# Expert rows weighted at their eviction and summed by accumulating fetches, in an attention and mixture-of-experts block

### What does this kernel compute?

```python
x = _layernorm(x + _L0_attn_ref(x, Wq, Wk, Wv, Wo, gate))
# feed-forward, T = 2048 tokens, E = 8 experts, K = 2 per token, F = 176, FS = 352
scores = jax.nn.softmax(x @ gate_weight.T)
topk_w, topk_idx = jax.lax.top_k(scores, K)
topk_w = topk_w / (jnp.sum(topk_w, axis=-1, keepdims=True) + 1e-20)
cw = zeros((T, E)).at[arange(T)[:, None], topk_idx].add(topk_w)
g = silu(einsum('th,efh->tef', x, w_gate)) * einsum('th,efh->tef', x, w_up)
expert_out = einsum('tef,ehf->teh', g, w_down)
y = einsum('te,teh->th', cw, expert_out)
y = y + (silu(x @ sw_gate.T) * (x @ sw_up.T)) @ sw_down.T
out = _layernorm(x + y)
```

### What does the change do?

The share of every slot is now made with the index of every slot: the one-hot matrix that gives a slot its token number gets two more column blocks, the share's f16 high part and its remainder, and one matmul of three times the width gives index and both parts. ScalarE scales the tile's rows by that share when it evicts them. The fetches are indirect DMAs with `compute_op=ALU.add` straight into `x_sb`; the second of a token tile waits for the first. VectorE's weighted adds are gone and the statistics come four steps after the first fetch. The seven weight transfers move from ScalarE's list to SyncE's, most of them earlier, and many stages of the timetable get other positions.

```diff
-WEIGHT_LOADS = {('w_load', 0): (12, 7), ('w_load', 1): (12, 7), ('w_load', 2): (13, 0), ('w_load', 3): (14, 0), ('w_load', 4): (14, 7), ('w_load', 5): (14, 11), ('w_load', 6): (15, 11)}
+LOADS_AT = {5: (0,), 6: (1,), 7: (2,), 8: (3,), 14: (4, 5), 15: (6,)}
-CHUNKS_AT = (-3, -2, -2, -2, -1, 0, 0, 1, 3, 9, 10, 12)
-DOWN_AT = {0: (3, 4, 5, 6), 1: (8, 10, 12, 13), 2: (15, 16, 18, 19), 3: (21, 24, 32, 33)}
+CHUNKS_AT = (-3, -3, -2, -2, -1, 0, 0, 1, 4, 10, 12, 14)
+DOWN_AT = {0: (1, 2, 4, 5), 1: (7, 10, 14, 15), 2: (17, 18, 19, 20), 3: (21, 33, 36, 40)}
 FETCH_AT = range(33, 33 + NT - TILES)
-COMBINE_LAG = 2
+SECOND_LAG = 2
+STATS_LAG = 4
...
         if k == NR:
-            order += [("fetch_first", n) for n in range(NT - TILES, NT)]
-        for lag, kind in ((0, "fetch"), (COMBINE_LAG, "combine")):
+            order += [("add_first", n) for n in range(NT - TILES, NT)]
+        for lag, kind in ((0, "add0"), (SECOND_LAG, "add1"), (STATS_LAG, "stats")):
             order += [(kind, n) for n, at in enumerate(FETCH_AT) if at + lag == k]
...
-                        ins = nc.tensor.matmul(g[:, 0:M], lo_hot[24 * b + k], hi_hot[:, M * k:M * (k + 1)], start=(k == 0), stop=(k == K - 1))
+                        ins = nc.tensor.matmul(g[:, 0:3 * M], lo_hot[24 * b + k], hi_hot[:, 3 * M * k:3 * M * (k + 1)],
+                                               start=(k == 0), stop=(k == K - 1))
...
-                nc.scalar.activation(y_sb[j % YRING], ps_y, ACT.Copy, scale=1.0 / WSCALE).then_inc(yt_taken, 1)
+                if j in FIRST_TILE:
+                    after_turn(act, ("idx", round_of(j)))
+                nc.scalar.activation(y_sb[j % YRING], ps_y, ACT.Identity, scale=share_sb[:, j:j + 1], bias=zero_sb[:, 0:1]).then_inc(yt_taken, 1)
...
-            def fetch(n, k, upto):
+            def add_rows(n, k, upto):
 
                 if n in (0, NT - TILES):
                     for ring in range(YRING):
                         pool.wait_ge(y_stored[ring], 16 * stored_tiles(ring, upto))
+                if k == 0:
+                    pool.wait_ge(y_taken, n + 1)
+                else:
+                    pool.wait_ge(rows_added[n % OUT_RING][0], 16 * (n // OUT_RING + 1))
                 if n >= OUT_RING:
-                    pool.wait_ge(combined, n - OUT_RING + 1)
-                nc.gpsimd.indirect_dma_start(fetched[n % OUT_RING][k], None, y_rows[0:upto * P, :],
-                                             bass.IndirectOffsetOnAxis(ap=slot_sb[:, k, n:n + 1], axis=0))\
-                    .then_inc(rows_fetched[n % OUT_RING][k], 16)
+                    pool.wait_ge(rows_added[n % OUT_RING][k], 16 * (n // OUT_RING))
+                nc.gpsimd.indirect_dma_start(x_sb[:, n, :], None, y_rows[0:upto * P, :],
+                                             bass.IndirectOffsetOnAxis(ap=slot_sb[:, k, n:n + 1], axis=0), compute_op=ALU.add)\
+                    .then_inc(rows_added[n % OUT_RING][k], 16)
...
                 elif kind == "idx":
-                    ins = nc.vector.tensor_copy(idx_sb[:, FIRST_TILE[b]:FIRST_TILE[b] + TILE_BOUND[b]], g[:, 0:TILE_BOUND[b]])
+                    M, at = TILE_BOUND[b], slice(FIRST_TILE[b], FIRST_TILE[b] + TILE_BOUND[b])
+                    nc.vector.tensor_copy(idx_sb[:, at], g[:, 0:M])
+                    link(nc.vector.tensor_scalar(w_tmp[:, 0:M], g[:, M:2 * M], 1.0 / WSCALE ** 2, None, ALU.mult))
+                    ins = nc.vector.scalar_tensor_tensor(out=share_sb[:, at], in0=g[:, 2 * M:3 * M], scalar=1.0 / WSCALE ** 2,
+                                                         in1=w_tmp[:, 0:M], op0=ALU.mult, op1=ALU.add)
...
-                link(nc.vector.tensor_tensor(hot, small(r, 1).unsqueeze(2).broadcast_to([P, 2 * M, K]),
-                                             tile_no[:, 0:K].unsqueeze(1).broadcast_to([P, 2 * M, K]), ALU.is_equal))
                 for k in range(2):
-                    half = hot[:, k * M:(k + 1) * M, :]
-                    link(nc.vector.tensor_tensor(half, half, token[:, N].unsqueeze(2).broadcast_to([P, M, K]), ALU.mult))
+                    link(nc.vector.tensor_tensor(hot[:, k, :, 0, :], small(r, 1)[:, k * M:(k + 1) * M].unsqueeze(2).broadcast_to([P, M, K]),
+                                                 tile_no[:, 0:K].unsqueeze(1).broadcast_to([P, M, K]), ALU.is_equal))
+                    for j in range(2):
+                        link(nc.vector.tensor_tensor(hot[:, k, :, 1 + j, :], hot[:, k, :, 0, :],
+                                                     w_parts[:, j, k, 0:M].unsqueeze(2).broadcast_to([P, M, K]), ALU.mult))
+                    link(nc.vector.tensor_tensor(hot[:, k, :, 0, :], hot[:, k, :, 0, :],
+                                                 token[:, N].unsqueeze(2).broadcast_to([P, M, K]), ALU.mult))
...
             def finish_rows(n):
 
                 t, row = n % TILES, x_sb[:, n, :]
-                add_rows(n, 1).then_inc(combined, 1)
-                dve.wait_ge(combined, n + 1)
+                dve.wait_ge(rows_added[n % OUT_RING][1], 16 * (n // OUT_RING + 1))
                 link(nc.vector.bn_stats(stats[:, t, :], row))
                 nc.vector.bn_aggr(mv[:, n, :], stats[:, t, :]).then_inc(stats_ready, 1)
```

More of the change, by code:

```diff
@@ L98 @@
-PROJECT_SECOND = {'q0': (1, 10), 'q1': (1, 10), 'rotate_q': (2, 0), 'split1_q.0': (2, 2), 'split1_q.1': (2, 5), 'low_q': (2, 3), 'k0': (2, 5), 'exp_q.0': (2, 5), 'k1': (2, 9), 'v0': (2, 13), 'rotate_k': (2, 15), 'exp_q.1': (3, 0), 'relu_q.0': (3, 1), 'relu_q.1': (3, 4), 'split1_k.0': (3, 6), 'split1_k.1': (3, 7), 'feat_q': (3, 8), 'low_k': (3, 11), 'exp_k.0': (3, 14), 'exp_k.1': (4, 0), 'relu_k.0': (4, 0), 'relu_k.1': (4, 2), 'feat_k': (4, 4), 'v1': (4, 4), 'kt0': (4, 8), 'kt1': (4, 13), 'memory': (5, 9), 'mem0': (5, 11), 'mem1': (5, 15), 'mem2': (6, 0), 'mem3': (6, 3)}
+PROJECT = {'xs_high.0': (-1, 10), 'xs_high.1': (-1, 14), 'xs_low': (0, 7), 'q0': (0, 10), 'q1': (0, 12), 'rotate_q': (1, 2), 'exp_q.0': (1, 7), 'k0': (1, 4), 'split1_q.0': (1, 5), 'split1_q.1': (1, 7), 'low_q': (1, 8), 'k1': (1, 12), 'rotate_k': (2, 1), 'exp_q.1': (2, 6), 'v0': (2, 3), 'split1_k.0': (2, 6), 'relu_q.0': (2, 8), 'relu_q.1': (2, 9), 'feat_q': (2, 10), 'exp_k.0': (2, 14), 'exp_k.1': (3, 1), 'relu_k.0': (2, 12), 'relu_k.1': (3, 1), 'split1_k.1': (3, 4), 'feat_k': (3, 3), 'low_k': (3, 4), 'v1': (3, 11), 'kt0': (3, 6), 'kt1': (4, 4), 'memory': (4, 8), 'mem0': (4, 13), 'mem1': (5, 0), 'mem2': (5, 3), 'mem3': (5, 8)}
@@ new lines @@
+PROJECT_SECOND = {'q0': (1, 10), 'q1': (1, 10), 'rotate_q': (2, 0), 'split1_q.0': (1, 15), 'split1_q.1': (2, 11), 'low_q': (2, 7), 'k0': (2, 5), 'exp_q.0': (2, 7), 'k1': (2, 9), 'v0': (2, 13), 'rotate_k': (3, 0), 'exp_q.1': (2, 9), 'relu_q.0': (3, 1), 'relu_q.1': (3, 2), 'split1_k.0': (3, 6), 'split1_k.1': (3, 6), 'feat_q': (3, 9), 'low_k': (3, 9), 'exp_k.0': (3, 15), 'exp_k.1': (4, 0), 'relu_k.0': (4, 0), 'relu_k.1': (4, 3), 'feat_k': (4, 4), 'v1': (4, 4), 'kt0': (4, 6), 'kt1': (4, 13), 'memory': (5, 9), 'mem0': (5, 11), 'mem1': (6, 2), 'mem2': (6, 7), 'mem3': (6, 8)}
@@ L104 @@
 )
-PROJECT_FIRST = {'feat_q': (3, 1), 'low_q.1': (3, 7), 'low_k.1': (3, 15), 'exp_k': (3, 13), 'relu_k': (4, 8), 'feat_k': (4, 9), 'kt0': (4, 13), 'kt1': (4, 14), 'memory': (5, 1), 'mem0': (5, 1), 'mem1': (5, 9), 'mem2': (5, 15), 'mem3': (6, 0)}
-FINISH = {'ct0': (0, 11), 'ct1': (0, 13), 'wo0': (0, 13), 'wo1': (0, 14), 'ln_guess': (1, 4), 'ln_apply': (1, 6), 'xt0': (1, 12), 'x_high0': (1, 14), 'xt1': (2, 0), 'x_high1': (3, 0), 'logits': (3, 8)}
-FINISH_THIRD = {'ct0': (0, 10), 'ct1': (0, 12), 'wo0': (1, 1), 'wo1': (1, 1), 'ln_guess': (1, 4), 'ln_apply': (1, 6), 'xt0': (1, 11), 'x_high0': (1, 12), 'xt1': (1, 12), 'logits': (2, 0), 'x_high1': (2, 4)}
@@ L111 @@
-LAST_FINISH = {-1: ('ot',), 0: ('ct0',), 1: ('ct1',), 2: ('wo0',), 3: ('wo1', 'ln_guess', 'ln_apply'), 6: ('xt0',), 7: ('xt1', 'x_high0', 'x_high1'), 8: ('logits',)}
+PROJECT_FIRST = {'feat_q': (3, 1), 'low_q.1': (3, 1), 'low_k.1': (3, 13), 'exp_k': (3, 8), 'relu_k': (4, 7), 'feat_k': (4, 6), 'kt0': (4, 12), 'kt1': (4, 13), 'memory': (5, 1), 'mem0': (5, 1), 'mem1': (5, 10), 'mem2': (5, 15), 'mem3': (6, 0)}
+FINISH = {'ct0': (0, 13), 'ct1': (0, 13), 'wo0': (1, 0), 'wo1': (1, 1), 'ln_guess': (1, 4), 'ln_apply': (1, 7), 'xt0': (1, 12), 'x_high0': (1, 14), 'xt1': (2, 0), 'x_high1': (3, 1), 'logits': (3, 4)}
@@ L114 @@
+FINISH_THIRD = {'ct0': (0, 11), 'ct1': (0, 15), 'wo0': (1, 1), 'wo1': (1, 1), 'ln_guess': (1, 3), 'ln_apply': (1, 5), 'xt0': (1, 12), 'x_high0': (2, 0), 'xt1': (1, 12), 'logits': (2, 0), 'x_high1': (2, 8)}
+LAST_FINISH = {-1: ('ot',), 0: ('ct0',), 1: ('ct1',), 2: ('wo0',), 3: ('wo1', 'ln_guess'), 4: ('ln_apply',), 6: ('xt0',), 7: ('xt1', 'x_high0'), 8: ('x_high1',), 9: ('logits',)}
 MAXT = (1, 2)
 GROUP = {'o_out': (1, 2), 'ot': (1, 7)}
```

(113 more changed lines are left out.)

3 lines of the change are left out of this document (removed).

### What does the profiler show before the change?

One profiled execution on the slowest core, in us unless ns is written; L12 is line 12 of the kernel. 1 busy time (PEld: TensorE's weight loads), 2 busy tenths in 40 slices (PEclk: granted clock), 3 DMA queues, 4 the chain that ended last, 5 costly groups with the idle time before them and its releaser, 6 DMA issues.

```text
span 505.5 us, 8915 instructions
## 1 busy us (share of the span) xinstructions
PE 437.2 (86%) x2690; PEld 216.0 (43%) x2690; DVE 369.3 (73%) x862; ACT 294.7 (58%) x613; POOL 203.6 (40%) x247
## 2 busy tenths in 40 slices
PE   5589999999988999999978698999999999996720
PEld 2324313432423442434424232357776787674510
DVE  0798878787897768888899867577645876456875
ACT  1423568578758658766696567665347444544451
POOL 7007620267164456161100520252542333457762
PEclk9869869999989989989999869999999999999975
DMA  6154010100100300104332230021142333445555
GB/s 198 63 192 156 1 63 2 48 17 3 53 13 2 104 2 1 53 13 134 115 90 84 59 81 19 12 67 50 46 121 64 89 89 104 119 114 157 147 151 184
DMA packets 30385, 38.95 MB, mean 77 GB/s; under 512 B 5644, under 2 KB 25708, under 8 KB 30252
## 3 DMA queue, kind: packets, MB, share of 16 engines
q1 hardware_dynamic: 25264, 22.75, 13.9%
q0 software_dynamic: 3744, 10.23, 8.1%
q10 hardware_dynamic: 1331, 5.41, 3.7%
HBM read 21.72 MB, written 10.22 MB: 63 GB/s over the span
## 4 chain that ended last, share of the span: by engine, by line
PE 63%; DVE 15%; issue 6%; ACT 6%; POOL 5%; DMA 4%; POOLq 0%; ACTq 0%; SPq 0%; DVEq 0%
PE bank L772 11%; PE bank L883 8%; PE bank L737 6%; PE bank L817 6%; PE bank L900 5%; DVE mx L1640 4%; PE bank L615 4%; ACT probs_w L1127 4%; PE bank L842 3%; DMA v_sb<-y_rows,slot_sb 3%; PE bank L610 2%; PE bank L788 2%; PE bank L672 2%; PE bank L679 2%; PE bank L725 1%
## 5 line engine op out<-in xcount | busy, mean ns | idle before, releaser
L1640 DVE TENSOR_REDUCE mx<-bank 128x1 f32<-128x512 f32 x256 | 164.1, 680 | 27.9 <-PE bank L883 27.5
L1127 ACT ACTIVATE probs_w<-bank 128x512 f32<-128x512 f32 x256 | 143.8, 598 | 62.0 <-PE bank L900 61.3
L883 PE MATMUL bank<-stack 48*128 48x512 f16 x256 | 91.2, 412 | 13.3 <-DVE mx L1640 7.4
L900 PE MATMUL bank<-stack 50*128 50x512 f16 x256 | 92.6, 409 | 10.4 <-ACT probs_w L1127 9.1
L772 PE MATMUL bank<-probs_w,v_sb 128*32 128x512 f32 x512 | 75.4, 663 | 0.7 <-ACT probs_w L1127 0.7
L883 PEld LDWEIGHTS bank<-stack 48*128 48x128 f16 x256 | 19.9, 95 | 90.5 <-DVE mx L1640 50.6
L817 PE MATMUL bank<-work,stack 128*128 x276 | 49.0, 313 | 5.4 <-issue 4.0
L1002 ACT ACTIVATE stack<-bank 128x176 f32<-128x176 f32 x46 | 14.6, 317 | 52.8 <-PE bank L817 52.7
L1194 POOL TENSOR_TENSOR work<-work,cs_sb 128x1024 f32<-128x1024 f32 x12 | 28.0, 2354 | 34.3 <-ACT work L943 34.3
L900 PEld LDWEIGHTS bank<-stack 50*128 50x128 f16 x256 | 20.7, 94 | 44.1 <-ACT probs_w L1127 40.3
L842 PE MATMUL bank<-probs_w,stack 88*128 x276 | 37.9, 273 | 0.9 <-DVE stack L1534 0.9
(11 more groups left out here) (191 smaller groups left out, 759.3 us busy)
## 6 DMA issues: line engine op xcount, KB each, us to landing
stack<-work SPq DMA_DIRECT2D x96, 64.0 KB, 2.6
y_rows<-stack SPq DMA_DIRECT2D x46, 128.0 KB, 2.6
stack<-wguT ACTq DMA_DIRECT2D x5, 704.0 KB, 4.3
xT_sb<-xT SPq DMA_DIRECT2D x4, 512.0 KB, 6.5
x_sb<-x SPq DMA_DIRECT2D x1, 2048.0 KB, 8.4
x_rows<-x_sb SPq DMA_DIRECT2D x4, 512.0 KB, 3.1
out<-x_sb SPq DMA_DIRECT2D x16, 128.0 KB, 3.1
linear<-wdT ACTq DMA_DIRECT2D x1, 1408.0 KB
```

What stands on the lines that cost most here:

```text
L883: nc.tensor.matmul(banks[max_bank(n)][:, :], qk[r0:r0 + KS, 0, i % RING, h // ROW_GROUPS, t * P:(t + 1) * P], qk[r0:r0 + KS, 1, i % RING, ...
L900: nc.tensor.matmul(banks[bank][:, :], qk[r0:r1, 1, j % RING, h // ROW_GROUPS, t * P:(t + 1) * P], qk[r0:r1, 0, j % RING, h // ROW_GROUPS, ...
L1127: nc.scalar.activation(probs[:, n % 8, :], banks[score_bank(n)][:, :], ACT.Exp, scale=SCALE)\
L1640: nc.vector.tensor_reduce(mx[:, i % 2, max_column(h, t):max_column(h, t) + 1], banks[max_bank(n)][:, :], AX_X, ALU.max)\
```

### How long did it take before?

| what | value |
|---|---|
| median time of the runs | 507.62 us |
| the profiled execution: its own time, its span | 507.3 us, 505.5 us |
| PE busy | 437.2 us (86%) |
| VectorE (DVE) busy | 369.3 us (73%) |
| ScalarE (ACT) busy | 294.7 us (58%) |
| GpSimd (POOL) busy | 203.6 us (40%) |
| mean granted TensorE clock | 0.93 |
| chain that ended last | PE 63%, DVE 15%, issue 6%, ACT 6%, POOL 5%, DMA 4% |

### What was expected?

The prediction took GpSimd's list, as much as PE, to bound the tail. Its terms, -1.4 - 0.5 + 1 + 1.2 - 2, gave about -1.7 us, so 506 us, with a range from 499 to 513.

### Did it help?

The edit cost 2.4% of the run time.

The changed kernel takes 521.70 us (median of four runs, 518.32 to 522.63) against 507.60 us; the ratio is 1.0238 with a 95% interval of 1.0154 to 1.0322. It is slower by about 2.4%, some 14 us. That it is slower is clear of the noise; that it is so by more than 2% is not, as the interval reaches down to 1.0154.

The account below looks back on a forecast made before the run.

Parts of the forecast that it names:

- The bound: In the tail, GpSimd's list bounds as much as PE: 32 fetches, 1.25 us apiece, back to back, no GpSimd instruction removed.
- 1 us at the end: After the last fetch: allowance of +1 us for the accumulating transfer's read-add-write, which no profile row prices.
- The rival: Tail: accumulating fetches cost GpSimd 0.3 us more per issue, 40-odd issues, +12 us, 519 us; slower by over 2%: 0.12.
- GpSimd's pause of 2.74 us: In the loop, before the last eight fetch issues: half of this pause was to be won, -1.4 us.
- one add of 0.48 us saved: At the end, behind the last transfer's landing: one VectorE add fewer, entered in the sum as -0.5 us.
- The 4.4 us: At the end: the last transfer was to land about 4.4 us after its issue.
- The wider one-hot: First round: five more 372-element operations, some 2.4 us of VectorE, half of them on the path, +1.2 us.
- The new positions and earlier weight transfers: Attention part, where VectorE is 73 to 85% busy: may give back some 2 us, entered as -2 us.

### Why was the prediction wrong?

**The main cause.** The prediction was 506 us, between 499 and 513, and 521.70 us were measured. The accumulating indirect fetch keeps GpSimd 1.555 us where the plain one keeps it 0.955 us. GpSimd's list already paced the tail, but for one pause of 2.74 us, so the 32 fetches lengthened it from 46.5 to 62.7 us between the first issue and the last: +16.2 us, where the whole span grew by 15.1 us. With the accumulation alone undone the kernel took 510.18 us, 1.0028 times the kernel before (0.9966 to 1.0089); with the accumulation alone put into the kernel before the ratio was 1.0417. With plain fetches and an idle memset before each, so that they came 1.80 us apart, it was 1.0306.

**The bound was right.** The prediction said that GpSimd's fetches, one every 1.25 us and back to back, pace the tail, and that the change takes not one instruction from that list. The run with VectorE's statistics moved out of the loop shows how hard this bound is in the changed kernel: the expert tiles ended 17 us sooner and the time did not fall. It stayed at 521.96 us, and from first tile to end at 177.3 us against 177.2.

**The step that failed.** The prediction put "the read-add-write of the accumulating transfer, which no row prices" into its sum as "1 us at the end". The new form was priced as a transfer, at its landing, and its issue was kept at the plain form's 1.25 us, so that the issue's own extra cost stood in the sum as nothing. The issue costs 0.6 us more, 32 times: 19.2 us, of which 2.7 filled the old pause, so that the fetches take 16.2 us longer. The landing does come later, 3.8 us after the issue in the median where it was 3.0, but that is paid once, and what follows the last issue is not longer (9.5 us after, 10.0 before). An instruction of a form that no row has should have had a price of its own at the engine that the same text had just named as the bound.

**The rival was the right mechanism at half its size.** It had 0.3 us more per issue over some 40 issues, 12 us and 519 us. Measured were 0.6 us over 32 fetches, since the gathers kept their 0.95 to 1.0 us. The forecast gave 0.12 to any time slower by over 2%. That was low, for all that spoke against this rival was that nothing in the trace showed it.

**GpSimd's pause of 2.74 us.** The prediction counted on half of it as a gain. It was filled, but by the longer fetches. With the accumulation undone the pause was back, at 2.64 us, because the eight last fetches wait for the last tiles' stores.

**The end: one add of 0.48 us saved, 1 us allowed.** Together the two terms made +0.5 us, and from the last issue to the end it went the other way, from 10.0 to 9.5 us. The allowance has about the size of the 0.8 us by which the transfer lands later, but these don't show at the end. The 4.4 us that the prediction gave the last transfer to land are, in the kernel before, those of the third from the end, issued at 493.05 us. For the two behind it VectorE did not wait, as it was still busy with adds and statistics. After the change it does wait for the last transfer, which lands 4.71 us after its issue. So the two terms can't be told apart here.

**The wider one-hot.** VectorE's 128x372 operations took 0.55 us each, eight of them against one of 0.93 and two of 0.55 us, with some small ones beside them: about 2.5 us more, where 2.4 were forecast. Whether half of it lay on the path, as the sum had it, can't be read: the first tile came 2.4 us later in the profiled execution, within the scatter of that stretch.

**The new positions and earlier weight transfers.** The 2 us that were to come back in the attention part can't be shown for the same reason. In the loop over the tiles the rest of the change saved about 3 us up to the first fetch, at least partly by moving two down products behind it. The kernel with plain fetches and all the rest of the change shows no net gain (ratio 1.0028), and its end is 3.7 us longer than that of the kernel before, with a wait of 5.75 us of VectorE for a fetch that the new order puts behind four others.

### What carries over to other kernels?

Before an operation is moved from one engine into another's DMA, look at which engine issues the DMA and whether its list is the bound of that stretch; there, a changed instruction form needs a measured price even if the number of instructions stays the same. Taking VectorE's 15.5 us of adds away brought no more than 0.5 us at the end, for they were off the bound, and GpSimd's added 19.2 us were on it. To test whether an engine's list is the floor, free the engine that waits for it, and put the same time back as idle work: the first changed nothing here, the second gave the loss back.

### What did the runs show of the hardware?

An accumulating indirect fetch of 128 rows of 1 KB holds GpSimd for 1.55 to 1.59 us in the mean of every kernel that had it, and a plain one for 0.95 to 1.0 us. It also moves in more packets. The software queue of the kernel before and of the kernel after, from their pages (packets, MB, share of 16 engines):

```profile
q0 software_dynamic: 3744, 10.23, 8.1%
```

```profile
q0 software_dynamic: 6816, 10.23, 10.5%
```

For the same 10.23 MB there are 3,072 packets more, 96 for each of the 32 fetches; with 16 accumulating fetches the queue had 5,280, again 96 for each. Before, 78 indirect transfers made 3,744 packets, 48 each, so an accumulating one has 144. Whether the time at GpSimd comes from these packets or from something else of the form was not tried.

The transfer also lands later. Issues of the kernel before and of the kernel after, with the median us from issue to landing:

```profile
v_sb<-y_rows,slot_sb POOLq DMA_INDIRECT x32, 3.0
```

```profile
x_sb<-y_rows,slot_sb POOLq DMA_INDIRECT x32, 3.8
```

The Trainium skill, "DMA: Bandwidth & Descriptors", section "Anatomy of one DMA — SWDGE (gpsimd) path", calls descriptor generation "small, variable" beside about 2.0 us of setup and completion. How much of an issue is that generation no run here shows. But the issue as a whole held GpSimd for 0.955 us, and for 1.555 us with the accumulation, which is not small here: the transfers overlap (landing 3.8 us after issues that come 1.855 us apart), the issues don't, and so the issue is what counts. The measurement decides. The same page, section "SWDGE vs HWDGE vs iDMA", has accumulation during a DMA on GpSimd's path alone; no run here tried another engine.

ScalarE's eviction of 128x256 from PSUM took 383 ns with a constant factor and 565 ns with a factor per partition and a bias. It lay off the path: the kernel with plain fetches had it too, and its time differed from that of the kernel before by less than the noise (0.9966 to 1.0089).

The part before the first expert tile took 343.4, 340.7, 341.9, 350.7, 338.4 and 337.7 us in six kernels whose code is the same up to there, and 341.0 and 347.6 us in the two with the old code there. The granted TensorE clock between 280 and 320 us was 0.83 in the changed kernel, 0.91 in the one of 340.7 us and 0.71 in the one of 350.7 us. That stretch alone doesn't order them: it was 0.95 in the one of 341.9 us, and 0.83 in both with the old code. The scatter moves the whole time by more than most terms of the prediction.
